# Eight slots of expert weights instead of four in a mixture-of-experts language model block

**Profile.** One profiled execution on the slowest core, in us unless ns is written; L12 is line 12 of the kernel. 1 busy time (PEld: TensorE's weight loads), 2 busy tenths in 40 slices (PEclk: granted clock), 3 DMA queues, 4 the chain that ended last, 5 costly groups with the idle time before them and its releaser, 6 DMA issues.

```text
span 684.8 us, 10814 instructions
## 1 busy us (share of the span) xinstructions
PE 578.6 (84%) x2384; PEld 343.6 (50%) x2385; DVE 302.9 (44%) x931; ACT 165.6 (24%) x430; POOL 251.5 (37%) x228
## 2 busy tenths in 40 slices
PE   0589989998989915799889989998999999999668
PEld 0535757575766712455445545554545555555323
DVE  4746767585858572133333333333333333333213
ACT  0305354453626220111111111111111111111102
POOL 2020232405050626144444444544444444454400
PEclk9969998999999865899999999999999999999968
DMA  7102997000000001388888989999888999898256
GB/s 243 54 16 68 303 405 299 31 15 31 15 31 15 31 0 26 84 255 248 250 251 253 252 260 261 259 263 259 255 258 259 267 260 268 253 267 232 35 156 245
DMA packets 62426, 123.88 MB, mean 181 GB/s; under 512 B 16415, under 2 KB 20511, under 8 KB 62288
## 3 DMA queue, kind: packets, MB, share of 16 engines
q1 hardware_dynamic: 45408, 103.60, 46.8%
q0 software_dynamic: 17008, 20.16, 14.0%
HBM read 102.60 MB, written 37.86 MB: 205 GB/s over the span
## 4 chain that ended last, share of the span: by engine, by line
DMA 37%; issue 23%; PE 20%; DVE 10%; POOL 6%; POOLq 1%; DVEq 1%; SPq 1%; ACT 0%; ACTq 0%
DMA y_odd_rows<-wkv_nat,sidx 29%; PE bank L1224 4%; DMA wo_nat<-xn_rows,gidx 4%; PE bank L1247 4%; POOL expert_lists L483 3%; PE bank L1080 2%; PE bank L1262 2%; POOL wo_nat L517 2%; DVE ids_row_i L780 1%; DMA expert_lists<-list_rec,dest 1%; PE bank L1211 1%; POOL w_row L472 1%; DMA lists<-expert_lists 1%; PE bank L1169 1%; DMA train_i<-L_tok_token_indices_dram 1%
## 5 line engine op out<-in xcount | busy, mean ns | idle before, releaser
L1224 PE MATMUL bank<-room,wo_nat 128*128 x520 | 180.8, 491 | 2.5 <-SPq L394 1.5
L517 POOL DMA_INDIRECT wo_nat<-xn_rows,gidx x68 | 71.2, 1046 | 184.3 <-DVE wkv_nat L1003 170.4
L1247 PE MATMUL bank<-room,hidT 96*128 x256 | 122.2, 600 | 0.0
L1224 PEld LDWEIGHTS bank<-room,wo_nat 128*128 128x128 f32 x520 | 94.0, 191 | 55.8 <-issue 4.3
L973 DVE SCALAR_TENSOR_TENSOR hid<-bank,lists,silu 128x192 f32<-128x192 f32 x65 | 27.2, 418 | 152.3 <-ACT silu L641 151.7
L641 ACT ACTIVATE silu<-bank 128x192 f32<-128x192 f32 x65 | 21.5, 331 | 287.3 <-PE bank L1224 287.3
L483 POOL DMA_INDIRECT expert_lists<-list_rec,dest x48 | 55.0, 1146 | 41.9 <-DVE my_slot L831 29.7
L1247 PEld LDWEIGHTS bank<-room,hidT 96*128 96x128 f32 x256 | 44.7, 195 | 31.3 <-issue 31.3
L1211 PEld LDWEIGHTS bank<-ident,wo_nat 128*128 128x128 f32 x264 | 39.8, 206 | 35.6 <-DMA wo_nat<-xn_rows,gidx 28.8
L522 POOL DMA_INDIRECT y_even_rows<-wkv_nat,sidx x33 | 52.6, 1594 | 13.7 <-issue 10.3
L522 POOL DMA_INDIRECT y_odd_rows<-wkv_nat,sidx x33 | 52.5, 1591 | 10.7 <-issue 10.7
(11 more groups left out here) (235 smaller groups left out, 609.4 us busy)
## 6 DMA issues: line engine op xcount, KB each, us to landing
room<-in_L_ffn_w_gate_dram SPq DMA_DIRECT2D x64, 384.0 KB, 4.0
room<-in_L_ffn_w_up_dram SPq DMA_DIRECT2D x64, 384.0 KB, 5.3
room<-in_L_ffn_w_down_dram SPq DMA_DIRECT2D x64, 384.0 KB, 8.9
xn_rows<-zeros SPq DMA_DIRECT2D x1, 4096.0 KB, 24.4
y_even_rows<-zeros SPq DMA_DIRECT2D x1, 4096.0 KB, 34.7
y_odd_rows<-zeros SPq DMA_DIRECT2D x1, 4096.0 KB, 30.1
out_dram<-wq_nat SPq DMA_DIRECT2D x16, 256.0 KB, 2.0
y_even_rows<-h SPq DMA_DIRECT2D x5, 256.0 KB, 2.0
```

Source lines behind the costliest of these rows:

```text
L517: nc.gpsimd.indirect_dma_start(xg[u].rearrange("p a c -> p (a c)"), None, xn_dram, bass.IndirectOffsetOnAxis(ap=gidx[u][:, 0:1], axis=0), ...
L1224: last = mm(bank[2 + u][:, 0:2 * I], xgT[u][:, c, :], wgu[:, bass.ds(slot, 1), :, c * I:(c + 1) * I].rearrange("p o w i -> p (o w) i"), st ...
L1247: last = mm(bank[6 + u][:, :], hidT[u][:, c, :], wdn[:, bass.ds(slot, 1), c * D:(c + 1) * D].rearrange("p o n -> p (o n)"), start=(c == 0) ...
```

**Old kernel.**

| | before |
|---|---|
| time, median of 3 runs | 688.63 us (682.19 to 690.63) |
| time of the profiled execution | 686.56 us |
| span of the profiled execution | 684.8 us |
| PE busy | 578.6 us (84%) |
| DVE busy | 302.9 us (44%) |
| ACT busy | 165.6 us (24%) |
| POOL busy | 251.5 us (37%) |
| moved by DMA | 123.88 MB, mean 181 GB/s |
| chain that ended last, by engine | DMA 37%, issue 23%, PE 20%, DVE 10%, POOL 6% |
| its largest line | scatter-add to `y_odd_rows`, 29% |
| SyncE's wait for `w_down` to land | 160.1 us in 59 waits |
| SyncE's wait for h2 | 105.4 us in 4 waits, the longest 34.6 us |

**Reference program.**

```python
h = W_eff[x]                                       # (16, 128, 512)
h = h + attn(layernorm(h), w_q, w_k, w_v, w_o)     # 32 heads of 16, 8 key-value heads
x = layernorm(h).reshape(-1, 512)
topk_w, topk_idx = jax.lax.top_k(softmax(x @ gate_weight.T), 8)
topk_w = topk_w / jnp.sum(topk_w, axis=-1, keepdims=True)
# for each token and each of its 8 experts e:
#   out = (silu(x @ w_gate[e]) * (x @ w_up[e])) @ w_down[e]     512 -> 192 -> 512
y = jnp.sum(outs * topk_w[:, :, None], axis=1)
h = h + y
```

**Change tried.** The number of slots goes from four to eight. `room` grows from 64 KB to 80 KB of each partition. The two buffers of activated rows (`hid`) and the two of their transposes (`hidT`) are no longer allocated but placed in the router's arrays `is_e` and `picked`. SyncE's code is not edited, but follows `SLOTS`: it loads eight experts before it clears the row arrays, and its loop has 7 turns of eight loads instead of 15 turns of four.

```diff
-SLOTS = 4
+SLOTS = 8
...
-        room = sb("room", [P, 2 * B * D])
-        assert SLOTS * (2 * C * I + IC * D) <= 2 * B * D
+        room = sb("room", [P, max(2 * B * D, SLOTS * (2 * C * I + IC * D))])
...
-        hid = [sb(f"hid{u}", [P, IP, IC]) for u in range(2)]
-        hidT = [sb(f"hidT{u}", [IP, IC, P]) for u in range(2)]
+        hid = [is_e[:, 4 * u:4 * u + 3, :].rearrange("p k e -> p (k e)").rearrange("p (a c) -> p a c", c=IC) for u in range(2)]
+        hidT = [picked[0:IP, 4 * u:4 * u + 4, :].rearrange("p k e -> p (k e)").rearrange("p (c t) -> p c t", c=IC)
+                for u in range(2)]
```

**Estimate beforehand.** The prediction took pairs of expert tiles to be paced closely by TensorE, the weights' landing and the scatter-add at once. Its sum was 688.6 - 9 + 9 = 688.6 us, about 689, range 673 to 706.

**Outcome.** The kernel now needs 1.5% more time.

| | before | after |
|---|---|---|
| time, median of 4 runs each, on one chip | 685.41 us | 697.92 us |
| range | 681.6 to 690.63 us | 688.82 to 698.98 us |
| ratio | | 1.0151, 95% interval 1.0085 to 1.0218 |
| span of the profiled execution | 684.8 us | 695.9 us |
| first down product (L1247) starts | 286.18 us | 301.12 us |

The kernel became slower by about 1.5%, by the ratio, which is not the quotient of the two medians (1.018). The two spans differ by 11.1 us, in three parts: the expert loop begins 14.9 us later, takes 5.1 us less, and what comes after it takes 1.3 us more.

The account below looks back on a forecast made before the run.

Parts of the forecast that it names:

- both terms: 9 us gained in the expert stage's pairs of tiles, and 9 us lost early at the second turn's h2.
- The early delay: Before the expert stage: four further loads delay the clearing 12 to 18 us; second turn's h2 and all behind 9 us late.
- The gain in the expert loop: Expert stage: eight slots remove the wait for weights, 10 to 20 us over 30 pairs at best; only 9 us counted.
- The step that failed: Expert stage: TensorE's 0.53 us idle, put down to SyncE's release, should go, 0.5 to 0.8 us of every pair.
- the scatter-add would not shorten while loads are in flight: Expert stage: the scatter-add of odd rows keeps its 8.49 us of a pair of 11.7 us, DMA share already 0.90.
- the aliased buffers cost nothing: Small buffers placed in the router's arrays: no time lost, since their shapes and instructions stay.
- The rival of a stage bound by bytes alone: Expert stage: weights' bytes bound it, 18 us shorter, time near 675 us; chance 0.22 of faster by over 2%.
- the slower case with a longer scatter-add: Expert stage: scatter-add 0.5 us longer in 32 pairs (+16 us), early delay stays, 710 us; chance 0.18 of slower by over 2%.

**Why the prediction was right in its range, and off in both terms.**

**The main cause.** The kernel is slower because four more experts, 4.7 MB, are loaded ahead of the clearing of three 4 MB arrays on the same queue. The first store of h2 waits for that clearing, and the second turn's h2 waits for the store. The store went out at 134.83 us instead of 116.88, TensorE stood still for 15.4 us, and the expert loop began 14.9 us later. With these loads added alone, unused beside four slots in use, the kernel took 700.1 us against 683.5 (ratio 1.026). With them moved behind the first turn's stores, all else of the change kept, it took 680.9 us (ratio 0.994).

**The early delay: found, and sized too small.** The prediction put the first store near 132 us and the second turn's h2 9 us late, with 12 to 18 us for the additional transfer. Counted from the issue of the first load, the first store went out after 52.2 us in the kernel before and after 72.5 us in the changed one: 20.3 us for 4.7 MB, or 232 GB/s. The prediction had used 256 to 403 GB/s; the 403 belongs to a stretch in which mostly zeros were written. In three other kernels with these loads in front (unused beside four slots, with an eighth of the weights in the loop, with a plain scatter), the same difference was 16.2 to 19.3 us, so part of the miss can be the spread of executions. Where the store went out at 131.2 or 132.1 us, the second store of h2 was 9.4 or 10.3 us late, as forecast; here, with the first store at 134.83, it was 13.0 us late. The part that the sum left out comes behind. Until the expert loop the delay grew by another 1.9 us, to 14.9, and by 2.0 to 3.1 us in the others, to 12.2 to 14.7. With the loads moved back it did not grow. In the stalled stretch the granted clock of TensorE was 0.60, and over the next 75 us 0.90 instead of 1.00, that is, part of the time at 1.2 GHz instead of 2.4, after TensorE had been idle. That the clock is all of it is likely and not shown, since later stretches at 1.2 GHz fall in different turns of each kernel.

**The gain in the expert loop: sized too large, from a wait that TensorE hardly had.** The prediction counted 9 us, since the landing of weights held SyncE and TensorE started right at its release in the stretch shown. SyncE's wait did go (160.1 us became 8.5 us), but the tiles came every 5.65 us instead of 5.68. The step that failed is the one from SyncE's wait to TensorE's gap, from one stretch to every pair. TensorE's own records put only 1.5 us in 3 waits between 300 and 620 us down to that release, and the stretch shown is one of the three. The gap of 3.34 us in it stands where the loop goes back to its start, once in two tiles, and much of it ahead of the transposes of the hidden rows (the activated product of gate and up), which need no weights. On average this gap was 2.83 us before the change, 0.73 us of it beyond the shortest and ahead of those transposes. It was 2.60 us after the change, and 2.79 us with the loads moved. The other tile's was 1.96 and 2.00 us.

What does hold the pace above TensorE's own work is the weights' traffic: with an eighth of the weights in the loop the gather and the scatter-add landed in 3.4 and 4.7 us instead of 7.0 and 8.1, both gaps were 1.94 us, and tiles came every 4.99 us. In the changed kernel half of this excess stands at the end of a turn, where the profile shows nothing that TensorE waited for, so its cause stays open, and nearly half where the gathered rows are waited for.

What eight slots bring lies at the end, where the last load goes out when 56 down products have begun instead of 60: tiles 55 to 63 took 41.0 us instead of 45.0, and 42.6 us with the loads moved. That is 2 to 4 us. The other microsecond or so by which the loop of the changed kernel was shorter is within what executions differ by, as a second kernel with four slots shows (353.0 us against 358.1).

**The steps that held.** The prediction said that the scatter-add would not shorten while loads are in flight: its median was 8.2 us before and 8.1 after. It said that the aliased buffers cost nothing: the product written into the router's array takes 418 ns, as it did into its own buffer, and the kernel with the loads moved keeps the aliasing and is faster than before. The rival of a stage bound by bytes alone, 18 us shorter, fell: four experts fewer in the loop shortened its middle by nothing that these runs show. So did the slower case with a longer scatter-add.

**The sum.** Predicted were 9 us gained and 9 us lost, no change, 689 us. Measured in the profiles were 5.1 us gained, of which 2 to 4 can be laid to the slots, 14.9 us lost and 1.3 us more after the loop, and a median of 697.9 us against 685.4. Both terms missed to the same side, so they did not cancel: the time lies within the stated range because the range is 33 us wide. The prediction started from a median of 688.6 us of three runs, and a fourth brought that to 685.4. Some of its working does not come out as written. Over 30 pairs, 0.5 to 0.8 us are 15 to 24 us and not 10 to 20. Its slower case adds up to 714 us and not 710, and the case bound by bytes to 680 us with the early delay or 671 without it, not 675. A pair of tiles took 11.4 us and not 11.7.

**What to carry to other kernels.**

A deeper prefetch has a cost where it is filled: ask what stands behind the first loads on the same queue, and how much slack that has. A waiting time in the record of a queue's issuer is worth only what the bottleneck's own record puts down to it: here 160.1 us of SyncE against 1.5 us of TensorE. Where a loop takes two tiles a turn, compare a stretch with the same half of the turn, and take the mean over many turns. To find what a stage would take without its traffic, load an eighth of the bytes with the same instructions: here it told at once 4.99 us of work from 0.66 us paid for traffic.

**What the runs showed of the hardware that was not expected.**

Small indirect DMAs beside a full load queue take about twice as long: the median of a gather of up to 128 rows of 2 KB went from 3.4 to 7.0 us and that of a scatter-add from 4.7 to 8.1, while the DMA share rose from 0.48 to 0.91. The same traffic delayed TensorE where its loop goes back to the start: from a down product to the next gate-and-up product it took 2.60 us there instead of 1.94, where the profile shows nothing that it waited for. The share says little of rates by itself: at 1.05 the clearing with zeros moved 408 GB/s, at 0.91 the weights with gathers and scatter-adds moved 264. And behind a stall of TensorE of 11 to 17 us the delay still grew by 1.9 to 3.1 us in four kernels, at a granted clock of 0.87 to 0.94 over the 75 us behind it.
